# Cross attention with three score banks and two task banks, projections of keys and queries placed ahead of the second maxima, and the packed output copied behind its values

## The chip, the cores and the metric

One core of a Trainium2 chip runs the whole program. The metric is the device time of one execution in microseconds (us), lower is better. The times below come from three executions; the profile comes from one more.

## The reference, cut to what matters

Eight batches of 512 tokens with 256 features pass a gated cross attention (16 heads of 16 features, keys and values from a context of 512 x 128), then a self attention and a mixture of experts. Only the first of the three stages has its work reordered here.

```python
x = x + tanh(g_xattn) * cross(layernorm(x), ctx, ctx, Wq, bq, Wk, bk, Wv, bv, Wo, bo)
# in cross, for every batch, 16 heads, d_k = 16:
scores = einsum('bhqd,bhkd->bhqk', qh, kh) / sqrt(16)
attn = softmax(scores, axis=-1)
out = einsum('bhqk,bhkd->bhqd', attn, vh)          # then concat @ Wo + bo
x = x + tanh(g_ffn) * ffn(layernorm(x))            # self attention, then 8 experts, top 2
```

## The kernel before, in words

**Stages.** `cross_stage` runs the cross attention over 8 batches: a first body, a hardware loop over batches 1 to 6, and a last body that already starts the self attention (`self_stage`), which is followed by the experts (`expert_stage`). Each engine has its own instruction stream, and the order in it is written by hand; semaphores tie the streams.

**Precision by splitting.** Keys, queries and row maxima are kept as a high and a low part (ScalarE writes the high part, VectorE the low part: `k_hi`, `k_lo`, `q_hi`, `q_lo`, `m_hi`, `m_lo`). The parts are stacked along the contraction in `k_slab` and `q_slab`, by DMA. Four heads are a pack. `load_pack(b, p)` (L259) is nine DMAs on the queue of SyncE: six for the keys, then, when the queries are split, three. `load_max(n, p)` (L279) is four small DMAs that put the negated row maxima into rows 96 to 99 of `q_slab`, so that the scores of the exponentials come out with the maximum subtracted.

**Units.** A batch is 16 units k: pack p = k // 4, block of 128 keys or queries c = k % 4. For each of four h, TensorE computes the scores for the row maxima of a pack two packs ahead (`max_scores`, L637, matmul L650; in units 0 to 3 pack 2 of this batch, in 4 to 7 pack 3, in 8 to 11 pack 0 of the next batch, in 12 to 15 pack 1) and the transposed scores of the current pack (`exp_scores`, L653, matmul L664). Behind h = 1 stands `weigh_values` (L667, L676) of the previous unit. VectorE takes the maxima (`row_maximum`, L529) out of `ps_s`, ScalarE the exponentials (L417) out of `ps_t`. The output of a pack gathers in `ps_o` and is copied by ScalarE (`copy_o`, L423).

**Banks.** PSUM has 8 banks here: `ps_s` 2, `ps_t` 2, `ps_o` 1, `ps_m` 3. S number i of a pack takes bank i % 2 and waits until the maximum that last read it is done. The same 8 banks are lent to the later stages under other names.

**Tasks.** All other matmuls of the cross attention are tasks that share `ps_m` in turn: X (normalized x transposed), K, Q, V (projections of the next batch), O (packed output of the batch before transposed), T (its normalized form transposed), W (projection by Wo), m (row maxima transposed; task m i concerns maxima tile 4b + i + 1). `TASKS` (L189) puts each in a unit and a place: A, which is between S1 and T1 for TensorE and behind the first exponential for ScalarE, or B, behind the unit. VectorE does its part of a task late (`tasks_before`, L219): of a B task of unit k behind the second maximum of unit k + 1, of an A task behind the fourth maximum of its unit. Before it writes, a task waits until its bank's previous task is read (`freed`, L225; `before`, L231). The tasks take the banks in their order, index % M_BANKS.

**SyncE's queue in a body**, in order: x and context of the next batch, `load_max(4b+1)`, `load_pack(b, 3)`, x again for the residual, `load_max(4b+2)`, `load_pack(b+1, 0)`, store of the result, `load_max(4b+3)`, `load_pack(b+1, 1)`, `load_max(4b+4)`, `load_pack(b+1, 2)`. The wait of an entry holds all behind it.

Of the kernel before, what the change touches and what calls it, by code (L numbers as in the profile page):

```python
# [18 lines left out]
B = 8  # L19
T = 512  # L20
# [8 lines left out]
PACKS = 4  # L29
HP = HEADS // PACKS  # L30
SLABS = HEADS // 2
S_BANKS, T_BANKS, M_BANKS = 2, 2, 3
A_AT, PV_AT = 1, 1
LN_EPS = 1e-5
RMS_EPS = 1e-6
# [34 lines left out]
Y_DEPTH = 4  # L70
Y_BUFS = 4
GROUP = 8


def cross_stage(nc, ctx, banks, side, where, x, ctxT, g_xattn, wq, bq, wk, bk, wv, bv, wo, bo, identity, key_rows, x1):
# [104 lines left out]
    def one(ap, b):  # L180
# [5 lines left out]

    TASKS = {(0, "A"): [("m", 0)], (0, "B"): [("O", 0)], (1, "A"): [("O", 1)],  # L189
# [5 lines left out]
    NORM_AT = 2  # L195
    FRONT, TAIL = "XKQV", "OTW"

# [44 lines left out]
    def sync(sp):  # L242
        def load_x(b, first=False):
            if not first:
                sp.wait_ge(xn_ready, QT * b)
            sp.dma_start(xt[:, :, :], one(x_v, b)).then_inc(x_loaded, 16)
            if not first:
                sp.wait_ge(v_done, 2 * b)
            sp.dma_start(ctx_sb[:, :], ctxT[bass.ds(b, 1)].rearrange("o p t -> p (o t)")).then_inc(ctx_loaded, 16)

        load_x(0, True)
        for dst, src in ((wk_sb, wk), (bk_sb, bk)):
            sp.dma_start(dst[:, :], src).then_inc(k_consts, 16)
        for dst, src in ((ident, identity), (bq_sb, bq)):
            sp.dma_start(dst[:, :], src).then_inc(q_consts, 16)
        sp.dma_start(wq_sb[:, :, :], wq.rearrange("(h p) n -> p h n", p=P)).then_inc(q_consts, 16)
        side["gate load"](sp)

        def load_pack(b, p, first=False):  # L259
            if first and p == 0:  # L260
                sp.wait_ge(slabs_set, 2)
            if p == 0:
                for split in (k_hi_ready, k_lo_ready):
                    sp.wait_ge(split, 2 * b + 2)
            if not first:
# [12 lines left out]

        def load_max(n, p, first=False):  # L279
            sp.wait_ge(m_hi_ready, n + 1)  # L280
            sp.wait_ge(m_lo_ready, n + 1)
            if not first:
                sp.wait_ge(st_ready, 16 * n - 48)
            for r, m in ((96, m_hi), (98, m_lo)):
                for i in range(2):
                    sp.dma_start(q_words[r:r + 2, 2 * p + i, :], m[2 * i:2 * i + 2, :].bitcast(F32))\
                      .then_inc(m_loaded[p % 2], 16)

        def body(b, first=False, last=False):
            if not last:  # L290
                load_x(b + 1)
            load_max(4 * b + 1, 1, first)
            if last:
                side["loads"](sp)
            if not first:
                load_pack(b, 3)
                sp.wait_ge(xbias_ready, b - 1)
                sp.dma_start(x_res[:, :, :], one(x_v, b - 1)).then_inc(xres_loaded, 16)
            load_max(4 * b + 2, 2, first)
            if not last:  # L300
                load_pack(b + 1, 0)
            if not first:
                sp.wait_ge(x1_ready, 2 * b)
                sp.dma_start(one(x1_v, b - 1), x1_sb[:, :, :]).then_inc(x1_stored, 16)
            load_max(4 * b + 3, 3, first)
            if not last:
                load_pack(b + 1, 1)
                load_max(4 * b + 4, 0)
                load_pack(b + 1, 2)

        for p in range(PACKS):
            load_pack(0, p, True)
        load_max(0, 0, True)
        body(0, first=True)
        with sp.Fori(1, B - 1) as b:
            body(b)
        body(B - 1, last=True)
        sp.wait_ge(xbias_ready, B - 1)
        sp.dma_start(x_res[:, :, :], one(x_v, B - 1)).then_inc(xres_loaded, 16)
# [64 lines left out]
    def scalar(act):  # L384
# [40 lines left out]
        def body(b, first=False, last=False):  # L425
            for k in range(16):
# [2 lines left out]
                    task(*t)  # L429
                for h in range(1, HP):  # L430
                    exp(b, k, h, first)
                if k % 4 == 0 and k > 0:
                    copy_o(b, k // 4 - 1, first)
                if k == 0 and not first:
                    copy_o(b - 1, 3, True)
                for t in tasks(b, k, "B", first, last):
                    task(*t)
                if last:
# [24 lines left out]
    def vector(dve):  # L463
# [59 lines left out]
        def row_maximum(n, par, c, t, first=False):  # L523
            i = 4 * c + t
            dve.wait_ge(s_ready, 16 * n + i + 1)
            if i == 0 and not first:
                dve.wait_ge(m_turned, n - 1)
            ps = first_bank(i) if first else ps_s[:, i % S_BANKS, :]
            dve.tensor_reduce(row_max[:, par, t, c:c + 1], ps, AX.X, ALU.max).then_inc(max_done, 1)  # L529

        def body(b, first=False, last=False):
# [46 lines left out]
    def tensor(pe):  # L578
# [58 lines left out]
        def max_scores(n, p, c, t, b, first=False):  # L637

            i = 4 * c + t
            if i == 0:  # L640
                pe.wait_ge(pack_loaded[p], PACK_LOAD * (b + 1))
            ps = first_bank(i) if first else ps_s[:, i % S_BANKS, :]
            if first:
                if n > 0 or i >= 4:
                    pe.wait_ge(max_done, 16 * n + i - 4 + 1)
            else:

                last = i - S_BANKS if i >= S_BANKS else i + (16 - i - 1) // S_BANKS * S_BANKS - 16
                pe.wait_ge(max_done, 16 * n + last + 1)
            pe.matmul(ps, q_slab[0:96, 2 * p + c // 2, t * P:(t + 1) * P],  # L650
                      k_slab[0:96, HP * p + c, :], start=True, stop=True).then_inc(s_ready, 1)

# [93 lines left out]
def self_stage(nc, ctx, banks, cross, side, place, late, x1, g_ffn, g1, wqT, wkvT, woT, g2, wrT, identity, key_rows,  # L746
# [52 lines left out]
    ps_p, ps_m = x_t, x_m[:, 0, :]  # L799

    def score_bank(v, a):
        return x_s[:, a, :] if v % 2 == 0 else x_m[:, 1 + a, :]

    consts = sem("consts")
    gp_set = sem("gp_set")
# [401 lines left out]
    def tensor(pe, k=None, had=None):  # L1207
# [73 lines left out]
        def scores(b, u, lo=0):  # L1281
# [5 lines left out]
                pe.wait_ge(q_ready, 2 * (b + n) + hp + 1)  # L1287
            past(pe, exp_done, 2 * g - 2)
            if lo > 0:
                for s, v in [cross["over"]["scores"]] if u == 5 else held[1] + held[2] if u == 6 else []:  # L1290
                    pe.wait_ge(s, v)
            for a in range(2):
                half = slice(KC * a, KC * a + KC)
                pe.matmul(score_bank(v, a), q_sb[half, hp, t * P:(t + 1) * P], (kv, k_up)[a][half, :],  # L1294
# [40 lines left out]
        elif k in SIDE:  # L1335
            if k == min(SIDE):
                pe.wait_ge(consts, 16 * 6)
                for bank in range(3):
                    held[bank] = cross["freed"](*had[bank])
            task(*SIDE[k], 0, held[0])  # L1340
            held[0] = [freed(*SIDE[k], 0)]
# [197 lines left out]
def expert_stage(nc, ctx, banks, late, ident, route, place, x_moe, base, w13T, w2T, steps, upto, tile_ids, blank, rows_x, rows_y,  # L1539
# [37 lines left out]

    x_s, x_t, o_bank, x_m = banks
    ps_h = (x_s, x_t)
    y_banks = (x_m[:, 1, :], x_m[:, 2, :], o_bank[:, :], x_m[:, 0, :])  # L1580
    ps_x, ps_t = x_t[:, 0, 0:D], x_t[:, 1, 0:D]
    x_first = (o_bank[:, 0:D], x_m[:, 0, 0:D])

# [768 lines left out]
```

## Time and profile before

| | |
|---|---|
| median of 3 executions | 1264.49 us (1262.3 to 1266.15) |
| the profiled execution | 1268.27 us, its span 1266.4 us |
| TensorE matmuls busy | 1143.2 us, 90% |
| VectorE busy | 907.8 us, 72% |
| ScalarE busy | 685.3 us, 54% |
| GpSimd busy | 330.0 us, 26% |
| granted TensorE clock, mean | 0.965 of full speed |

The cross attention fills roughly the first half of the span. S is L650, T is L664 in what follows. "PEld" is TensorE's weight load, which the profile lists apart and which runs ahead of the matmul; a wait is mostly seen at it. A matmul that starts on an idle array shows a start about 0.1 us early and so a longer duration. In the timeline a number of equal instructions in a row is merged (x4), and a bracket gives the idle time before and what ended it.

### The profile page before, as it was taken

The page shows a single profiled execution, that of the slowest core. Times are in us where ns is not written, and L with a number is a line of the kernel's source. Part 1 is how long each engine was busy: PE and PEld are TensorE (multiplying, and loading weights), DVE is VectorE, ACT ScalarE, POOL GpSimd, SP SyncE. Part 2 cuts the span into 40 slices and gives each one's busy share as a digit, 9 for nine tenths or more (in the row PEclk, how much of TensorE's full clock was granted, in tenths as well). Part 3 has the DMA queues.
Part 4 walks back from the last instruction along what each step waited for, and adds up shares of the span by engine and source line. Part 5 has one row for each costly group of instructions (what it writes and reads, how often), then busy time and mean ns, then how long its engine had stood idle before and what let it go on. Part 6 is the DMA issues. An engine that isn't in the chain of part 4 may idle for free.

```text
span 1266.4 us, 23928 instructions
## 1 busy us (share of the span) xinstructions
PE 1143.2 (90%) x6640; PEld 727.7 (57%) x6641; DVE 907.8 (72%) x2076; ACT 685.3 (54%) x1531; POOL 330.0 (26%) x544
## 2 busy tenths in 40 slices
PE   4899999999999999979889999999988889999970
PEld 2454545545454545534356666666667778888860
DVE  3877778786867778665467888888875756666656
ACT  2266666565566666556646666666664424444430
POOL 2000101010100101004334347563443204444440
PEclk8699999999999999999999999999999999999995
DMA  4413332233313332242002452345457523333329
GB/s 108 95 27 76 68 74 69 61 92 67 83 51 75 67 85 58 59 108 72 34 18 108 143 185 104 136 165 177 143 169 281 179 56 103 98 100 100 100 91 374
DMA packets 68822, 134.82 MB, mean 106 GB/s; under 512 B 13216, under 2 KB 37152, under 8 KB 68768
## 3 DMA queue, kind: packets, MB, share of 16 engines
q1 hardware_dynamic: 60096, 110.87, 30.4%
q0 software_dynamic: 6528, 17.90, 4.0%
q10 hardware_dynamic: 2144, 5.38, 1.2%
q8 instruction: 28, 0.46, 0.1%
q14 instruction: 26, 0.21, 0.1%
HBM read 61.16 MB, written 40.98 MB: 81 GB/s over the span
## 4 chain that ended last, share of the span: by engine, by line
PE 72%; DVE 13%; ACT 5%; issue 4%; DMA 4%; SPq 1%; POOL 0%; DVEq 0%; ACTq 0%; POOLq 0%
PE at_ps_s L650 10%; PE at_ps_o L676 9%; PE at_ps_s L2019 8%; DVE xa_row_max L529 7%; PE at_ps_t L664 7%; PE at_ps_o L1277 4%; PE at_ps_t L1263 3%; PE at_ps_m L2007 3%; PE at_ps_m L593 2%; PE at_ps_m L1239 2%; PE at_ps_m L1227 2%; PE at_ps_m L626 2%; PE at_ps_s L1294 2%; DMA mo_y_in<-rows_y_scratch 2%; PE at_ps_m L1294 1%
## 5 line engine op out<-in xcount | busy, mean ns | idle before, releaser
L529 DVE TENSOR_REDUCE xa_row_max<-at_ps_s 128x1 f32<-128x512 f32 x496 | 319.2, 685 | 139.1 <-PE at_ps_s L650 138.0
L417 ACT ACTIVATE xa_probs<-at_ps_t 128x512 f32<-128x512 f32 x512 | 285.2, 597 | 184.5 <-PE at_ps_t L664 183.5
L650 PE MATMUL at_ps_s<-xa_k_slab,xa_q_slab 96*128 96x512 f32 x496 | 236.9, 480 | 15.4 <-DMA xa_q_slab<-xa_q_lo 6.9
L664 PE MATMUL at_ps_t<-xa_q_slab,xa_k_slab 100*128 100x512 f32 x512 | 211.6, 417 | 0.4 <-ACT xa_probs L417 0.4
L650 PEld LDWEIGHTS at_ps_s<-xa_k_slab,xa_q_slab 96*128 96x128 f32 x496 | 95.3, 193 | 172.7 <-DVE xa_row_max L529 140.3
L676 PE MATMUL at_ps_o<-xa_probs,xa_v_aug 128*32 128x512 f32 x1024 | 137.2, 608 | 1.0 <-ACT xa_probs L417 0.9
L336 POOL TENSOR_TENSOR xa_tick<-xa_tick 128x1 f32<-128x1 f32 x40 | 9.6, 239 | 446.1 <-PE at_ps_o L676 373.7
L664 PEld LDWEIGHTS at_ps_t<-xa_q_slab,xa_k_slab 100*128 100x128 f32 x512 | 97.8, 192 | 24.5 <-ACT xa_probs L417 12.5
L1791 ACT ACTIVATE mo_s_act<-at_ps_s 128x256 f32<-128x256 f32 x72 | 27.6, 384 | 102.7 <-PE at_ps_s L2019 102.7
L1530 POOL DMA_INDIRECT rows_x_scratch<-ro_x_rows,mo_slots x64 | 71.8, 1123 | 19.4 <-issue 19.4
L1742 POOL DMA_INDIRECT rows_y_scratch<-mo_stage,mo_dest_u x72 | 70.9, 985 | 16.4 <-issue 8.5
L1263 PEld LDWEIGHTS at_ps_t<-xa_ident,sa_probs 128*128 128x128 f32 x512 | 60.4, 145 | 24.2 <-issue 13.8
L1263 PE MATMUL at_ps_t<-xa_ident,sa_probs 128*128 128x128 f32 x512 | 69.4, 280 | 4.7 <-DVE sa_probs L1144 4.7
L1913 DVE TENSOR_TENSOR mo_h_full<-mo_s_act,at_ps_s 128x256 f32<-128x256 f32 x72 | 30.3, 421 | 56.4 <-ACT mo_s_act L1791 56.4
L1277 PE MATMUL at_ps_o<-sa_pT,sa_values 128*64 128x128 f32 x1024 | 70.6, 280 | 0.0
L1144 DVE TENSOR_SCALAR sa_probs<-sa_probs,sa_r_inv 128x512 f32<-128x512 f32 x128 | 61.6, 524 | 2.3
L2019 PE MATMUL at_ps_s<-mo_w_hi,mo_x_hi 128*128 x144 | 57.7, 401 | 5.8 <-DVE mo_x_lo L1886 4.5
L1079 ACT COPY sa_pT<-at_ps_t 128x512 f32<-128x512 f32 x64 | 37.4, 584 | 46.5 <-PE at_ps_t L1263 43.4
L972 POOL TENSOR_TENSOR sa_tick<-sa_tick 128x1 f32<-128x1 f32 x87 | 18.1, 213 | 167.1 <-DVE sa_mv L1118 110.3
L1277 PEld LDWEIGHTS at_ps_o<-sa_pT,sa_values 128*64 128x64 f32 x1024 | 55.1, 138 | 11.2 <-issue 8.3
L1179 DVE COPY sa_pT<-at_ps_t 128x512 f32<-128x512 f32 x64 | 43.7, 683 | 18.7 <-PE at_ps_t L1263 18.0
L2019 PE MATMUL at_ps_s<-mo_w_lo,mo_x_hi 128*128 x144 | 57.0, 396 | 0.0
(232 smaller groups left out, 2423.1 us busy)
## 6 DMA issues: line engine op xcount, KB each, us to landing
mo_x_tiles<-rows_x_scratch SPq DMA_DIRECT2D x72, 129.0 KB, 2.1
xa_k_slab<-xa_k_hi SPq DMA_DIRECT2D x128, 64.0 KB, 2.4
xa_q_slab<-xa_q_hi SPq DMA_DIRECT2D x64, 128.0 KB, 2.4
ro_x_rows<-sa_xn SPq DMA_DIRECT2D x16, 512.0 KB, 4.1
mo_y_in<-rows_y_scratch SPq DMA_DIRECT2D x16, 512.0 KB, 8.7
mo_stage<-in_w13T SPq DMA_DIRECT2D x9, 512.0 KB, 3.3
xa_xt<-in_x SPq DMA_DIRECT2D x8, 512.0 KB, 3.2
xa_k_slab<-xa_k_lo SPq DMA_DIRECT2D x64, 64.0 KB, 2.3
```

Source lines behind the costliest of these rows:

```text
L417: act.activation(probs[:, i % 8, :], ps_t[:, i % T_BANKS, :], ACT.Exp, scale=DK ** -0.5).then_inc(exp_done, 1)
L529: dve.tensor_reduce(row_max[:, par, t, c:c + 1], ps, AX.X, ALU.max).then_inc(max_done, 1)
L650: pe.matmul(ps, q_slab[0:96, 2 * p + c // 2, t * P:(t + 1) * P], k_slab[0:96, HP * p + c, :], start=True, stop=True).then_inc(s_ready, 1)
L664: pe.matmul(ps_t[:, i % T_BANKS, :], k_slab[0:100, HP * p + h, c * P:(c + 1) * P], q_slab[0:100, 2 * p + h // 2, :], start=True, stop=True ...
L676: mm = pe.matmul(ps_o[32 * j:32 * j + 32, :], v_aug[:, c, HP * p + j, :], probs[:, (HP * k + j) % 8, :], start=(c == 0), stop=(c == QT - 1 ...
L1144: dve.tensor_scalar(probs[:, v % 4, a, :], probs[:, v % 4, a, :], r_inv[:, a:a + 1], None, ALU.mult)\
L1179: dve.tensor_copy(pT[:, u % 2, 1, :, :].rearrange("p c q -> p (c q)"), ps_p[:, 1, :]).then_inc(p_copied[1], 1)
L1263: mm = pe.transpose(ps_p[:, a, c * P:(c + 1) * P], probs[:, u % 4, a, c * P:(c + 1) * P], ident[:, :])
L1277: mm = pe.matmul(ps_o[KC * a:KC * a + KC, t * P:(t + 1) * P], values[:, c, :], pT[:, v % 2, a, c, :], start=(c == 0), stop=(c == QT - 1), ...
L1530: pool.indirect_dma_start(rows_x, bass.IndirectOffsetOnAxis(ap=slots[:, j, t:t + 1], axis=0), x_rows[:, j, t, :], None).then_inc(scattered ...
L1742: pool.indirect_dma_start(rows_y, bass.IndirectOffsetOnAxis(ap=dest_u[:, n:n + 1], axis=0), tile_y(n), None)\
L2019: mm = pe.matmul(ps_h[0][:, u % 2, :], x[:, 0, u % 2, h * P:(h + 1) * P], w[:, bass.ds(values[u + 2] + h * 2 * F, 2 * F)], start=(n == 0), ...
```

## The change

The score banks become three (`S_BANKS`), the task banks two (`M_BANKS`). The sixteen S of a pack take banks 0, 1, 2 in turn, except the last, which takes bank 1. Nine tasks move by half a unit to two units (K1, X0, X1, Q1, V0, V1 and the maxima tasks m1, m2, m3), so that no place holds two tasks. `load_pack(b + 1, 0)` is issued ahead of `load_max(4b + 2)`. `copy_o` stands behind the second exponential of a unit instead of the fourth. The self attention and the experts take a bank of `x_s` where they had the third of `x_m`.

```diff
-S_BANKS, T_BANKS, M_BANKS = 2, 2, 3
+S_BANKS, T_BANKS, M_BANKS = 3, 2, 2
+S_AT = [0, 1, 2] * 5 + [1]
+def held_by(banks, i):
+    return next(j for j in range(i - 1, i - 1 - len(banks), -1) if banks[j % len(banks)] == banks[i])
...
-    TASKS = {(0, "A"): [("m", 0)], (0, "B"): [("O", 0)], (1, "A"): [("O", 1)],
-             (1, "B"): [("O", 2)], (2, "A"): [("O", 3)], (2, "B"): [("K", 0), ("X", 0)],
-             (3, "B"): [("X", 1), ("m", 1)], (4, "B"): [("Q", 0), ("K", 1)], (5, "B"): [("Q", 1)],
-             (6, "A"): [("T", 0)], (6, "B"): [("T", 1)], (7, "A"): [("W", 0)],
-             (7, "B"): [("W", 1), ("m", 2)], (8, "A"): [("V", 0)], (8, "B"): [("V", 1)],
-             (11, "B"): [("m", 3)]}
+    TASKS = {(0, "A"): [("m", 0)], (0, "B"): [("O", 0)], (1, "A"): [("O", 1)], (1, "B"): [("O", 2)],
+             (2, "A"): [("O", 3)], (2, "B"): [("K", 0)], (3, "A"): [("K", 1)], (3, "B"): [("X", 0)],
+             (4, "A"): [("X", 1)], (4, "B"): [("Q", 0)], (5, "A"): [("Q", 1)], (5, "B"): [("m", 1)],
+             (6, "A"): [("T", 0)], (6, "B"): [("T", 1)], (7, "A"): [("W", 0)], (7, "B"): [("W", 1)],
+             (8, "A"): [("m", 2)], (8, "B"): [("V", 0)], (9, "A"): [("V", 1)], (12, "A"): [("m", 3)]}
...
-            load_max(4 * b + 2, 2, first)
             if not last:
                 load_pack(b + 1, 0)
+            load_max(4 * b + 2, 2, first)
...
                 for h in range(1, HP):
                     exp(b, k, h, first)
-                if k % 4 == 0 and k > 0:
-                    copy_o(b, k // 4 - 1, first)
-                if k == 0 and not first:
-                    copy_o(b - 1, 3, True)
+                    if h == PV_AT and k % 4 == 0 and k > 0:
+                        copy_o(b, k // 4 - 1, first)
+                    if h == PV_AT and k == 0 and not first:
+                        copy_o(b - 1, 3, True)
...
-            ps = first_bank(i) if first else ps_s[:, i % S_BANKS, :]
+            ps = first_bank(i) if first else ps_s[:, S_AT[i], :]
...
-                last = i - S_BANKS if i >= S_BANKS else i + (16 - i - 1) // S_BANKS * S_BANKS - 16
-                pe.wait_ge(max_done, 16 * n + last + 1)
+                pe.wait_ge(max_done, 16 * n + held_by(S_AT, i) + 1)
...
-        return x_s[:, a, :] if v % 2 == 0 else x_m[:, 1 + a, :]
+        return x_s[:, a, :] if v % 2 == 0 else (x_s[:, 2, :], x_m[:, 1, :])[a]
...
-    y_banks = (x_m[:, 1, :], x_m[:, 2, :], o_bank[:, :], x_m[:, 0, :])
+    y_banks = (x_s[:, 2, :], x_m[:, 1, :], o_bank[:, :], x_m[:, 0, :])
```

## Rows read from the trace of the kernel before

**Rows 1.** The page's groups: line, engine, operation, count; busy, mean; idle before, releaser.

```profile
L650 PEld LDWEIGHTS at_ps_s<-xa_k_slab,xa_q_slab 96*128 96x128 f32 x496 | 95.3, 193 | 172.7 <-DVE xa_row_max L529 140.3
```

**Rows 2.** Waits of one batch (269.5 to 340.6): total, times, longest.

```profile
PEld at_ps_s L650 <- DVE xa_row_max L529: 18.7, 31, 1.3
```

**Rows 3.** Timeline of a plain unit: start, us, engine, instruction, idle before.

```profile
312.75 0.50 PE L650 MATMUL at_ps_s<-xa_k_slab,xa_q_slab 96*128 96x512 f32 x1
...
313.08 0.39 PE L664 MATMUL at_ps_t<-xa_q_slab,xa_k_slab 100*128 100x512 f32 x1
...
313.51 1.08 ACT L417 ACTIVATE xa_probs<-at_ps_t 128x512 f32<-128x512 f32 x2 [1.05 <-PE at_ps_t L664]
...
314.02 0.19 PEld L650 LDWEIGHTS at_ps_s<-xa_k_slab,xa_q_slab 96*128 96x128 f32 x1 [0.52 <-DVE xa_row_max L529]
...
314.96 0.40 PE L664 MATMUL at_ps_t<-xa_q_slab,xa_k_slab 100*128 100x512 f32 x1
...
315.29 1.07 PE L676 MATMUL at_ps_o<-xa_probs,xa_v_aug 128*32 128x512 f32 x8
...
316.29 0.50 PE L650 MATMUL at_ps_s<-xa_k_slab,xa_q_slab 96*128 96x512 f32 x1
```

**Rows 4.** Chain of waits, 262 to 300: start, us on the chain, instruction.

```profile
282.82 0.43 PE at_ps_s L650
283.26 0.23 PE at_ps_t L664
...
283.96 1.72 PE at_ps_m L593 x4
285.68 0.86 PE at_ps_m L598 x2
...
294.84 0.44 PE at_ps_m L619 x4
```

**Rows 5.** Timeline of the batch's head, units 0 to 3.

```profile
264.16 0.50 PE L650 MATMUL at_ps_s<-xa_k_slab,xa_q_slab 96*128 96x512 f32 x1
...
265.90 0.67 DVE L497 SCALAR_TENSOR_TENSOR xa_m_lo<-at_ps_m,xa_m_hi 4x512 fp32r<-4x512 f32 x1
...
266.55 0.66 PE L613 MATMUL at_ps_m<-xa_ident,xa_o_pack 128*128 128x128 f32 x4 [1.19 <-ACT xa_o_pack L423]
...
276.48 0.42 DVE L511 TENSOR_TENSOR xa_o_tok<-at_ps_m,xa_r_sum 128x256 f32<-128x256 f32 x1
...
278.03 0.74 DVE L492 SCALAR_TENSOR_TENSOR xa_k_lo<-at_ps_m,xa_bk,xa_k_hi 128x512 fp32r<-128x512 f32 x1
```

**Rows 6.** Timeline: T3 of unit 6 and S2 of unit 8.

```profile
294.44 0.39 PE L664 MATMUL at_ps_t<-xa_q_slab,xa_k_slab 100*128 100x512 f32 x1
...
305.27 0.50 PE L650 MATMUL at_ps_s<-xa_k_slab,xa_q_slab 96*128 96x512 f32 x1
```

**Rows 7.** Timeline around m3's low part and pack 2; landing of L276's DMAs.

```profile
320.24 0.67 DVE L497 SCALAR_TENSOR_TENSOR xa_m_lo<-at_ps_m,xa_m_hi 4x512 fp32r<-4x512 f32 x1
...
320.62 0.50 PE L650 MATMUL at_ps_s<-xa_k_slab,xa_q_slab 96*128 96x512 f32 x1
...
328.85 0.59 SPq L276 DMA_DIRECT2D xa_q_slab<-xa_q_lo  x1
...
DMA to landing us min/median/max: 2.3/2.4/2.4
```

**Rows 8.** Timeline: weight load of S0 of unit 0, this batch and the next.

```profile
261.46 0.19 PEld L650 LDWEIGHTS at_ps_s<-xa_k_slab,xa_q_slab 96*128 96x128 f32 x1 [0.52 <-DVE xa_row_max L529]
...
332.52 0.19 PEld L650 LDWEIGHTS at_ps_s<-xa_k_slab,xa_q_slab 96*128 96x128 f32 x1 [0.52 <-DVE xa_row_max L529]
```

**Rows 9.** Last batch: timeline of S behind pack 3; stretch with busy times, clock, DMA.

```profile
569.31 0.79 PE L650 MATMUL at_ps_s<-xa_k_slab,xa_q_slab 96*128 96x512 f32 x1 [5.31 <-DMA xa_q_slab<-xa_q_lo]
...
573.18 0.77 PE L650 MATMUL at_ps_s<-xa_k_slab,xa_q_slab 96*128 96x512 f32 x1
...
571.00:573.00 2.00, 2.00 (x9) 0.20 (x8) 1.27 (x2) 0.77 (x2) 2.00 (x4) 0.50 0.01 4
```

More of the change, by code:

```diff
@@ L641, in max_scores @@
                 pe.wait_ge(pack_loaded[p], PACK_LOAD * (b + 1))
-            ps = first_bank(i) if first else ps_s[:, i % S_BANKS, :]
+            ps = first_bank(i) if first else ps_s[:, S_AT[i], :]
             if first:
@@ L1289, in scores @@
             if lo > 0:
-                for s, v in [cross["over"]["scores"]] if u == 5 else held[1] + held[2] if u == 6 else []:
-                    pe.wait_ge(s, v)
+                for s, least in [cross["over"]["scores"]] if u == 5 else held[1] if u == 6 else []:
+                    pe.wait_ge(s, least)
             for a in range(2):
@@ L1337, in tensor @@
                 pe.wait_ge(consts, 16 * 6)
-                for bank in range(3):
+                for bank in range(M_BANKS):
                     held[bank] = cross["freed"](*had[bank])
```

## The prediction

> **Words used.** A batch of the cross attention is 16 units (k = 0 to 15). In a unit TensorE issues S0 T0 S1 T1 PV S2 T2 S3 T3: S are the scores whose maxima VectorE takes (L650, L529), T the transposed scores that ScalarE exponentiates (L664, L417), PV the weighing of the previous unit's values (L676). A task in place A stands between S1 and T1, in place B behind T3. All times are of batch 3 of the profiled execution.
>
> **What bounds the kernel now.** I read the page first: TensorE is 90% busy (the table above), and the one large idle item of its weight loads is that of S, waiting for VectorE's maxima [rows 1]. A batch takes 71.06 us (S0 of unit 0 at 261.46, of the next batch at 332.52 [rows 8]); six of the eight batches repeat it. The waits of one batch give S 18.7 us behind the maxima in 31 waits [rows 2]. Most of that is no loss: it is the time in which PV streams and the load of S2 could not be used. A plain unit in the timeline [rows 3] shows the rest. It takes 3.54 us (312.75 to 316.29). S0 is held 0.52 us by the maximum of S2; S1 is held likewise.
>
> What TensorE would need without waits comes from the chain of waits [rows 4]: S or T 0.23 to 0.24, S after PV 0.43, a transposing task (X, O, T, m) 0.44, a Q task 1.72, a K task 0.86, V as K, W as Q. With PV at 1.00 and 0.32 from T1 to PV [rows 3] a plain unit is 3.08 us. So a plain unit loses 0.46 us, and there are six or seven in a batch. Units with K, Q, W or V tasks already run at this rate.
>
> The head of the batch is different: from the maxima of unit 0 (S2 at 264.16) through m_lo, the statistics, the O normalizations and xn to the low half of K0 (278.03 to 278.77) VectorE has no pause worth naming [rows 5]. TensorE's visible wait in there, 1.19 us for the copied pack before O0 [rows 5], sits under this.
>
> **The change, part by part.**
>
> Three score banks. S0 and S1 need no longer wait for the maxima of S2 and S3 in the same breath. What is late next is the pair of T banks, which stay two. From T2's start (313.08) the exponentials run 313.51 to 314.59 [rows 3]; T0 of the next unit may load when the first is done (T2 + 1.03, matmul at + 1.12), T1 when the second is done (T2 + 1.51, matmul at + 1.60). Then 0.32 to PV, 1.00 to S2, 0.34 to T2: a plain unit becomes 3.26 us, a gain of 0.28, not 0.46. In the order S_AT entry 15 uses the bank of 13 and S1 of the next pack that of 15. There S1 waits as now: the maximum of S3 ends S2 + 1.82, S1 loads at + 1.88, and with the m task behind it S2 to S2 is 3.98 us.
>
> Two task banks. Each task now waits for the one two places before it. VectorE empties an A task only behind the unit's fourth maximum, so the next A task can be late. Four places matter, walked on the times of rows 3 to 5. K1 moves to (3, A) and waits for O3's normalization, which VectorE ends at 276.90 [rows 5]: K1 277.07, T1 277.94, S2 of unit 3 at 279.26. Its maxima and K1's low half (0.74) end at 281.75, so X1 in (4, A) starts at 281.9 in place of 281.4; S2 of unit 4 283.66; Q0 284.70 to 286.42; Q1 287.14 to 288.86; S2 of unit 5 290.18; m1 follows in place B. Q1's low half ends 292.66, so T0 in (6, A) starts at 292.8 in place of 292.4. From T3 of unit 6 (295.38) to S2 of unit 8 I take 9.95 us: today's 10.83 (294.44 to 305.27 [rows 6]) less V0 (0.88), which moves behind it. S2 of unit 8 comes at 305.33; today it comes at 305.27. So this stretch changes by +0.06 us although V0 left it: 0.9 us went into the new bank waits. The bound below is no such waits (-1.2), above the double (+1.3).
>
> The packed output. copy_o moves from behind the fourth exponential to behind the second. ScalarE would start it when PV ends (PV + 1.06) and end it at + 1.7; T2's data are ready at + 1.76, so it fills a hole that is there. It removes the 1.19 us wait before O0, but VectorE's chain above it stays: worth 0. Were it not moved, the T banks would pay its 0.59 us in four units of a batch.
>
> The SyncE queue. load_pack(b+1, 0), nine DMAs, goes ahead of load_max(4b+2), four DMAs. m1's low half comes in unit 6 at about 294.4; Q1's low half is ready at 292.7 and its three DMAs are issued by 294.5, so load_max is issued from 294.5 to 297 and lands near 299, ahead of T0 of unit 8 at 303: 0. If that slack of 4 us were gone, each us would be paid.
>
> The maxima tasks m2 and m3. This is the part that decides. m3 moves from (11, B) to (12, A). VectorE serves a B task behind the next unit's second maximum but an A task behind the fourth. Today m_lo of m3 ends at 320.91, 0.29 us after S2 of unit 12 starts (320.62) [rows 7]. In place A it ends as m0's does in unit 0: 264.16 to 266.57, that is S2 + 2.41 [rows 5]. Behind it SyncE has in order load_max(4b+4), load_pack(b+1, 2), the loads of x: from m_lo's end to the last pack DMA 7.94 us (320.91 to 328.85), landing 2.4 us later, at 331.25 [rows 7]. S0 of the next batch reads that pack, and today starts at 332.52 [rows 8], 1.27 us after it. After the change the pack lands at S2(12) + 2.41 + 7.94 + 2.4 = + 12.75, while TensorE wants it at S2(12) + 3 x 3.26 + 1.05 = + 10.83. TensorE waits 1.9 us there, in every batch. In slack: 1.27, less 2.12 for the later m_lo, less 1.07 for the faster units. From S0, 2.58 us without waits bring S2: S2(12) to S2(0) is 15.33, with some 0.1 to wake 15.4, against 14.60 today: **+0.8 us**.
>
> The same chain for m2, now in (8, A), and pack 1: S2(8) + 12.75 + 2.58 = 15.33 to S2(12); TensorE alone needs 4.84 (unit 9 with V0, V1) + 2 x 3.26 + 3.98 = 15.34. Today it is 15.35: a tie, 0.
>
> **Sum.** A steady batch: +0.06 + 0 + 0.8 = +0.9 us, six times 5.4. The first batch has no O, T and W tasks; its units 6 and 7 are plain and m2 no longer waits there, while its end pays the same +0.8: estimated -0.7. In the last batch the pack-3 load stands behind the next stage's loads on SyncE and TensorE waits 5.31 us for it at 569.31 [rows 9]; what units 0 to 3 gain is lost there, three plain units gain 0.28 each, m1 comes out of this wait into unit 5 (0.44): -0.4. The self attention and the experts only swap bank names, as many as before: 0. Total +4.3 us: 1268.27 us of the profiled execution becomes 1272.6, and the median of 1264.49, which lies 3.8 below it, 1268.8. About 0.3% (3.8 us) is what a measurement can tell from no change.
>
> **Rivals.**
> (1) The packs land in time, because the maxima tasks or the queue go faster than I read: then the batch is +0.06 and 0, and its last stretch 9.78 + 3.98 = 13.8 against 14.60: -0.8 a batch, with the first batch at -2.3: 1264.5 - 4.8 - 2.3 - 0.4 = 1257 us, **faster**. It needs the load chain to be 1.9 us shorter; but its thirteen issues stand back to back on one queue, so nothing in it can shrink; only m_lo could come earlier.
> (2) The bank waits of the head are smaller than walked (nothing in the trace has two task banks), and the pack wait stands: at the bound of -1.2 a batch 1261.6; halfway 1265: **no change**.
> (3) The bank waits are double: 8 us more, 1277, **slower**.
> (4) The wait of 1.9 us becomes so long that the granted clock falls. After the wait of 5.31 us the clock is 0.50 for some 4 us [rows 9]: S0 to S2 take 3.87 us (569.31 to 573.18) in place of 2.58. Seven times 1.3 us or more: 1278 to 1282. The waits of 1.2 us in today's batches leave the clock at 1.00. The Trainium skill (TensorE: Matmul & The Clock Gate, "HAM oscillation — how this bites in real kernels") describes such a loop, in which a DMA wait in every turn puts the array back to half clock each time; by that rule this rival holds, by the rows it needs a wait nearer to 5 than to 2 us.
>
> **Chances.** Forecast (load chain binds, +1.5 to +8 us) 0.52; (1) 0.20; (2) 0.14; (3) 0.09; (4) 0.05. The forecast lies little above the limit of 3.8 us, so part of it counts as no change: slower 0.50, same 0.30, faster 0.20. The range must hold case (1) in part and (3) in part: 1257 to 1276. The forecast's own range is 1266 to 1272.5.
>
> **What would show it.** Right: in each batch a weight load of S (new L650) waiting near 2 us for the DMA into q_slab, seven times, directly before m0; plain units of 3.2 to 3.3 us in which T waits for the exponentials; O0 without its 1.19 us; K1, X1 and T0 waiting for VectorE; a batch of 72 us. Wrong: a batch below 70.5 us; no DMA wait at unit 0; plain units of 3.5 us (the third bank does nothing) or of 3.08.

## The result and the profile after

The changed kernel takes 1272.15 us (median of 16 executions, 1266.85 to 1281.48) where the kernel before takes 1264.16 us (16 executions beside it, 1262.3 to 1266.98). The ratio is 1.0069 [1.0057, 1.0081]: **slower**. By the medians that is 8.0 us. The profiled execution took 1281.48 us, the slowest of the 16, and its granted clock, 0.952, the lowest: the others lie between 0.953 and 0.965, the fastest of them, 1266.85 us, at 0.965, the clock of the kernel before. So a part of what follows is particular to this execution, and the text keeps it apart.

The page of the kernel after, with the lines that answer to [rows 1] and to the table of before (groups: busy, mean ns, idle before and releaser):

```profile
span 1279.6 us, 23942 instructions
...
PE 1156.7 (90%) x6640; PEld 734.3 (57%) x6641; DVE 903.5 (71%) x2076; ACT 687.8 (54%) x1531; POOL 329.8 (26%) x544
...
L657 PE MATMUL at_ps_s<-xa_k_slab,xa_q_slab 96*128 96x512 f32 x496 | 233.8, 474 | 23.2 <-DMA xa_q_slab<-xa_q_lo 22.1
...
L657 PEld LDWEIGHTS at_ps_s<-xa_k_slab,xa_q_slab 96*128 96x128 f32 x496 | 97.8, 197 | 160.2 <-DVE xa_row_max L538 74.2
...
L671 PEld LDWEIGHTS at_ps_t<-xa_q_slab,xa_k_slab 100*128 100x128 f32 x512 | 99.9, 196 | 49.9 <-ACT xa_probs L426 33.0
```

The waits of S that the profile puts down to the maxima are 74.2 us in all, against 140.3 in [rows 1]. That is no measure of the gain: the whole idle time before these weight loads is 160.2 us against 172.7, and what the third bank is worth is measured in experiment 7. T now waits 33.0 us for the exponentials (12.5 us before). And S, as a matmul, waits 22.1 us for the DMA that brings the low half of the queries; the waits say in how many places (total, times, longest):

```profile
PE at_ps_s L657 <- DMA xa_q_slab<-xa_q_lo: 22.1, 9, 7.1
```

Two of the nine, one in the start of the first batch and one before pack 3 of the last, are in the kernel before too (the second with 5.31 us in [rows 9], 7.1 us here); seven are new. Here is the timeline of the kernel after: S0 of unit 0 at the end of each of the seven batches, and between them the batch from 191.83 to 263.91, the one of this execution in which the clock stayed up (start, us, engine, instruction, idle before). Its times lie 69.76 us before those of the batch that the prediction walks.

```profile
118.17 0.49 PE L657 MATMUL at_ps_s<-xa_k_slab,xa_q_slab 96*128 96x512 f32 x1 [2.53 <-DMA xa_q_slab<-xa_q_lo]
...
191.83 0.49 PE L657 MATMUL at_ps_s<-xa_k_slab,xa_q_slab 96*128 96x512 f32 x1 [1.70 <-DMA xa_q_slab<-xa_q_lo]
...
194.40 0.50 PE L657 MATMUL at_ps_s<-xa_k_slab,xa_q_slab 96*128 96x512 f32 x1
...
235.53 0.50 PE L657 MATMUL at_ps_s<-xa_k_slab,xa_q_slab 96*128 96x512 f32 x1
...
243.68 0.50 PE L657 MATMUL at_ps_s<-xa_k_slab,xa_q_slab 96*128 96x512 f32 x1
...
245.09 0.19 PEld L671 LDWEIGHTS at_ps_t<-xa_q_slab,xa_k_slab 100*128 100x128 f32 x1 [0.42 <-ACT xa_probs L426]
...
247.01 0.50 PE L657 MATMUL at_ps_s<-xa_k_slab,xa_q_slab 96*128 96x512 f32 x1
...
251.00 0.50 PE L657 MATMUL at_ps_s<-xa_k_slab,xa_q_slab 96*128 96x512 f32 x1
...
252.74 0.67 DVE L506 SCALAR_TENSOR_TENSOR xa_m_lo<-at_ps_m,xa_m_hi 4x512 fp32r<-4x512 f32 x1
...
261.36 0.60 SPq L285 DMA_DIRECT2D xa_q_slab<-xa_q_lo  x1
...
261.80 0.40 PE L671 MATMUL at_ps_t<-xa_q_slab,xa_k_slab 100*128 100x512 f32 x1
...
263.91 0.49 PE L657 MATMUL at_ps_s<-xa_k_slab,xa_q_slab 96*128 96x512 f32 x1 [1.71 <-DMA xa_q_slab<-xa_q_lo]
...
337.39 0.79 PE L657 MATMUL at_ps_s<-xa_k_slab,xa_q_slab 96*128 96x512 f32 x1 [1.69 <-DMA xa_q_slab<-xa_q_lo]
...
412.15 0.61 PE L657 MATMUL at_ps_s<-xa_k_slab,xa_q_slab 96*128 96x512 f32 x1 [1.67 <-DMA xa_q_slab<-xa_q_lo]
...
485.76 0.49 PE L657 MATMUL at_ps_s<-xa_k_slab,xa_q_slab 96*128 96x512 f32 x1 [1.70 <-DMA xa_q_slab<-xa_q_lo]
...
559.00 0.68 PE L657 MATMUL at_ps_s<-xa_k_slab,xa_q_slab 96*128 96x512 f32 x1 [1.53 <-DMA xa_q_slab<-xa_q_lo]
```

The middle rows answer to [rows 3, 6, 7, 8]. S2 of unit 12 starts at 251.00; the low part of m3 ends at 252.74 + 0.67 = 253.41, 2.41 us behind it; the last DMA of pack 2 is issued at 261.36, 7.95 us later; S0 of the next batch starts at 263.91, 2.55 us after that. TensorE's last start before it is at 261.80, which leaves 2.11 us from start to start, of which one T takes 0.23. The batch takes 263.91 - 191.83 = 72.08 us, against 71.06 in [rows 8].

The other batches are longer, without a longer wait: S0 to S0 gives 73.66, 73.48, 74.76, 73.61 and 73.24. The stretches of the kernel after show why (us; busy of PE, PEld, DVE, ACT, POOL; then granted clock, DMA share, GB/s). The first two lines are of the undisturbed start at 191.83, the others of the start at 337.39:

```profile
190.30:191.30 1.00, 0.00 (x0) 0.00 (x0) 0.46 (x1) 0.48 (x1) 0.00 (x0) 1.00 0.69 156
193.30:194.30 1.00, 1.00 (x9) 0.16 (x8) 0.44 (x1) 0.90 (x2) 0.00 (x0) 1.00 0.59 225
335.90:336.90 1.00, 0.00 (x0) 0.00 (x0) 0.42 (x1) 0.45 (x1) 0.00 (x0) 1.00 0.69 152
336.90:337.90 1.00, 0.51 (x1) 0.51 (x2) 0.00 (x0) 0.00 (x0) 0.00 (x0) 0.69 0.80 217
337.90:338.90 1.00, 1.00 (x4) 0.52 (x3) 0.59 (x1) 0.17 (x1) 0.00 (x0) 0.50 0.88 346
...
342.90:343.90 1.00, 1.00 (x4) 0.69 (x3) 0.80 (x2) 0.53 (x1) 0.00 (x0) 0.50 0.00 0
344.90:345.90 1.00, 1.00 (x7) 0.60 (x6) 1.00 (x4) 0.60 (x1) 0.00 (x0) 1.00 0.00 0
```

At 337 the clock goes from 1.00 (2.4 GHz) to 0.50 (1.2 GHz) while S0 starts, and it is back by 345. The idle time before is the same as at 191, where nothing fell. In this execution the clock fell at six of the seven waits and stayed at 0.50 for 3.4 to 6.8 us. It need not fall with the wait itself: behind the starts at 263.91 and 485.76 S0 still runs at full speed (0.49 us), and the clock falls about 1.7 us after it. m0 to m0 the six batches sum to 441.3 us (119.07 to 560.33), against 6 x 71.07 = 426.4 before: +14.8, of which 6 x 1.0 = 6.0 is the wait less what the faster units gain, and 8.8 the clock. The span of the profiled execution grew by 13.2 us, 1.6 less than that. The m0 of the first of these batches comes 1.2 us earlier than before (119.07 against 120.23). The rest lies in the last batch and behind it: stretches from the last batch's m0 to its last T and from there to the end, first of the kernel before, then of the kernel after.

```profile
546.72:617.14 70.42, 62.22 (x302) 29.22 (x300) 34.75 (x75) 41.59 (x77) 25.45 (x53) 0.95 0.27 84
617.14:1266.40 649.26, 574.71 (x3942) 437.05 (x3940) 471.84 (x1278) 329.63 (x886) 256.15 (x374) 0.96 0.40 138
...
560.33:633.07 72.74, 64.34 (x302) 30.73 (x300) 34.59 (x75) 41.71 (x77) 25.46 (x53) 0.89 0.26 80
633.07:1279.60 646.53, 575.59 (x3942) 438.71 (x3940) 471.37 (x1278) 329.52 (x886) 255.86 (x374) 0.96 0.41 139
```

The last batch took 2.3 us more in this execution, at a clock of 0.89, and what follows it 2.7 us less. The self attention and the experts do the same work in every kernel here, and still they take from 641.5 us (experiment 5) to 649.3 us (the kernel before) in the fourteen profiles. A whole time or a mean clock therefore carries some microseconds that have nothing to do with the change; the length of a batch in the cross attention does not, and the experiments go by it first.

### The profile page after: what moved, and what is told of

The parts are those of the page before. It is cut to its first block, busy times and chain, and to the rows that moved or that the text cites. A ratio compares the mean times of both kernels' runs of the same rounds, so it can differ in the third digit from the quotient of the medians.

```text
span 1279.6 us, 23942 instructions
## 1 busy us (share of the span) xinstructions
PE 1156.7 (90%) x6640; PEld 734.3 (57%) x6641; DVE 903.5 (71%) x2076; ACT 687.8 (54%) x1531; POOL 329.8 (26%) x544
## 4 chain that ended last, share of the span: by engine, by line
PE 69%; DVE 11%; DMA 6%; ACT 5%; issue 4%; SPq 4%; POOL 0%; DVEq 0%; ACTq 0%; POOLq 0%
PE at_ps_s L657 8%; PE at_ps_s L2026 8%; PE at_ps_o L683 8%; PE at_ps_t L671 7%; DVE xa_row_max L538 4%; PE at_ps_o L1284 4%; PE at_ps_s L1301 4%; PE at_ps_t L1270 3%; PE at_ps_m L1234 2%; PE at_ps_m L602 2%; PE at_ps_m L1246 2%; SPq L279 2%; PE at_ps_m L635 2%; DMA mo_y_in<-rows_y_scratch 2%; DMA xa_q_slab<-xa_q_lo 2%
## 5 line engine op out<-in xcount | busy, mean ns | idle before, releaser
L657 PE MATMUL at_ps_s<-xa_k_slab,xa_q_slab 96*128 96x512 f32 x496 | 233.8, 474 | 23.2 <-DMA xa_q_slab<-xa_q_lo 22.1
L671 PE MATMUL at_ps_t<-xa_q_slab,xa_k_slab 100*128 100x512 f32 x512 | 227.1, 448 | 1.1 <-DVE xa_row_max L538 0.4
L657 PEld LDWEIGHTS at_ps_s<-xa_k_slab,xa_q_slab 96*128 96x128 f32 x496 | 97.8, 197 | 160.2 <-DVE xa_row_max L538 74.2
L683 PE MATMUL at_ps_o<-xa_probs,xa_v_aug 128*32 128x512 f32 x1024 | 142.3, 629 | 0.9 <-ACT xa_probs L426 0.9
L1537 POOL DMA_INDIRECT rows_x_scratch<-ro_x_rows,mo_slots x64 | 71.3, 1114 | 19.4 <-issue 19.4
L1141 DVE TENSOR_REDUCE sa_neg_max<-at_ps_s 128x1 f32<-128x512 f32 x96 | 63.3, 682 | 16.2 <-PE at_ps_s L1301 11.7
L1301 PE MATMUL at_ps_s<-sa_kv,sa_q 64*128 64x512 f32 x128 | 72.7, 648 | 2.1 <-ACT sa_probs L1079 2.1
L1270 PEld LDWEIGHTS at_ps_t<-xa_ident,sa_probs 128*128 128x128 f32 x512 | 60.5, 145 | 23.9 <-issue 13.6
L1079 ACT ACTIVATE sa_probs<-at_ps_s,sa_neg_max 128x512 f32<-128x512 f32 x96 | 66.2, 693 | 3.1 <-DVE sa_neg_max L1141 3.1
```

Of the source, the lines that this page charges most:

```text
L671: pe.matmul(ps_t[:, i % T_BANKS, :], k_slab[0:100, HP * p + h, c * P:(c + 1) * P], q_slab[0:100, 2 * p + h // 2, :], start=True, stop=True ...
L683: mm = pe.matmul(ps_o[32 * j:32 * j + 32, :], v_aug[:, c, HP * p + j, :], probs[:, (HP * k + j) % 8, :], start=(c == 0), stop=(c == QT - 1 ...
L1079: act.activation(probs[:, v % 4, a, :], score_bank(v, a), ACT.Exp, bias=neg_max[:, v % 4, a:a + 1], scale=1.0, accum_out=r_sum[:, v % 4, a ...
L1270: mm = pe.transpose(ps_p[:, a, c * P:(c + 1) * P], probs[:, u % 4, a, c * P:(c + 1) * P], ident[:, :])
L1537: pool.indirect_dma_start(rows_x, bass.IndirectOffsetOnAxis(ap=slots[:, j, t:t + 1], axis=0), x_rows[:, j, t, :], None).then_inc(scattered ...
```

## The experiments

Batches are measured from one m0 to the next (L617) in each kernel's profile, where S0 stands 0.8 us ahead. Each time is a median, and each ratio is to the kernel before run beside it: 1264.89 us for the first four, 1264.76 for the next four, 1263.06 for the last four.

### 1. Pack 2 ahead of the maxima of m3

```diff
 # SyncE's queue
-                load_max(4 * b + 4, 0)
                 load_pack(b + 1, 2)
+                load_max(4 * b + 4, 0)
```

> The change as it is, but SyncE issues load_pack(b+1, 2) ahead of load_max(4b+4). Theory (the changed kernel is late because pack 2 is queued behind m3's low part, and loses more because the granted clock falls behind that wait): no wait of S for the DMA at unit 0, a steady batch of 70.2 to 70.4 us, mean clock back at 0.965, 1257 us (-0.6% against before). Rival A (the waits at the two task banks make it late): the batch stays at 72 us or more and the time at 1268 or above. Rival B (the clock falls for another reason): no DMA wait, but a clock of 0.955 to 0.96 and 1260 to 1263.

1258.37 us, ratio 0.9942 [0.9925, 0.9959]: faster than both kernels. The timeline of this kernel shows the queue and two m0; the last line, a stretch over the batches, shows the clock:

```profile
187.55 0.60 PE L617 MATMUL at_ps_m<-xa_ident,xa_row_max 128*4 128x128 f32 x4
...
248.32 0.59 SPq L285 DMA_DIRECT2D xa_q_slab<-xa_q_lo  x1
249.17 1.25 SPq L295 DMA_DIRECT2D xa_q_slab<-xa_m_hi  x2
...
258.15 0.60 PE L617 MATMUL at_ps_m<-xa_ident,xa_row_max 128*4 128x128 f32 x4
...
100.00:540.00 440.00, 428.48 (x2122) 221.72 (x2114) 329.58 (x602) 275.94 (x501) 39.66 (x96) 1.00 0.31 72
```

The pack's last DMA is issued 9.8 us before m0, and the seven waits are gone (9.9 us of DMA waits in 2 places are left). A batch is 258.15 - 187.55 = 70.60, 1.5 us below the undisturbed 72.08. So the order of two lines in SyncE's queue carries the whole loss and more: 1272.15 - 1258.37 = 13.8 us by the medians, 16 by the ratios (1.0069 less 0.9942). Seven times 1.5 is 10.4, which leaves 3 to 6 for the clock that fell with the waits. The mean clock did not come back to 0.965 as expected: it is 0.960 to 0.968, and 0.960 with 1261.01 us in the profiled execution, which is what rival B names. But the clock is at 1.00 over all steady batches here; its low stretches lie in the start, the last batch and behind it.

### 2. m3 back in its old place

```diff
-... (12, "A"): [("m", 3)]}
+... (11, "B"): [("m", 3)]}
```

> The change with m3 back in (11, B). Theory: m3's low part ends about 2 us earlier against unit 12, so the pack lands before it is wanted; TensorE pays about 0.8 us in front of m3 for the last maximum of unit 11 instead. A batch of 70.6 to 70.8 us, clock 0.965, 1259 to 1260 us. Rival A (task banks): no change from the changed kernel, 1268 or more.

1261.11 us, ratio 0.9972 [0.9956, 0.9989], batches of 70.93. The half unit by which m3 moved is what makes the pack late. It is 0.33 us a batch slower than experiment 1; there m3's transposes are seen to wait 0.68 us for a maximum, which they do not in place A.

### 3. The wait filled with other matmuls

TensorE's stream, behind unit 15 of all batches but the last; the matmuls write a task bank that nobody reads then:

```diff
+                if k == 15 and not last:
+                    pe.wait_ge(v_new_ready, 2 * b + 4)
+                    for h in range(DH):
+                        pe.matmul(ps_m[:, 0, :], wq_sb[:, h, 0:P], xnT[:, h, :], start=(h == 0), stop=(h == DH - 1))
```

> The change with the cost of one Q task (two products of 512 columns in plain float32, 1.72 us, result unused) added behind unit 15, in the time in which TensorE waits for pack 2. Theory: the wait of 2.1 us is filled but for 0.3 us, the pack comes when it came, the batch stays at 72.1 us; the clock no longer falls, so the mean clock is 0.965 or above and the time 1267 to 1268, 4 to 5 us below the changed kernel although it does more work, with little spread. Rival B (the clock falls for another reason than the idle wait): 1272 as the changed kernel, or more.

1270.07 us (1267.61 to 1274.09), ratio 1.0037 [1.0016, 1.0059]. The filling matmuls and the S0 behind them in the timeline:

```profile
186.90 0.39 PE L671 MATMUL at_ps_t<-xa_q_slab,xa_k_slab 100*128 100x512 f32 x1
187.13 1.88 PE L709 MATMUL at_ps_m<-xa_xnT,xa_wq 128*128 128x512 f32 x4
188.99 0.50 PE L657 MATMUL at_ps_s<-xa_k_slab,xa_q_slab 96*128 96x512 f32 x1
```

They take up the wait (1.86 us from L709 to S0), and a stretch over all seven starts shows the clock at 1.00:

```profile
100.00:550.00 450.00, 438.19 (x2143) 226.44 (x2143) 329.58 (x602) 275.43 (x501) 39.66 (x96) 1.00 0.30 69
```

Every batch now takes 72.07 us but the last, 71.93: with no idle array, no batch of 73 or 74 is left, and the wait itself still costs its +1.0. That ties the longer batches to the idle time. The shorter time is less than expected: 2.1 us by the medians, 4.0 by the ratios (1.0069 less 1.0037), and the two intervals just touch. The mean clock, expected at 0.965 or above, is 0.959 to 0.963: the falls in the stages behind are still in it. One execution of this kernel took 1274.09 us; where, only a profile of it could say.

### 4. m3 half a unit later

```diff
-... (12, "A"): [("m", 3)]}
+... (12, "B"): [("m", 3)]}
```

> The change with m3 half a unit later still, in (12, B). Theory: m3's low part comes behind the second maximum of unit 13, so pack 2 lands some 1.1 us later and TensorE idles about 3 us at unit 0; +1 us a batch from the chain and a clock that falls every time (+1.4 to 2.7 us each): 1279 to 1286 us, clock 0.95. Rival A: no change from 1272.

1285.72 us, ratio 1.0167 [1.0143, 1.0191]. The wait grows by 1.2 us. In the timeline of this kernel, one of the starts at half clock and then the next start, with the stretch of its batch:

```profile
193.05 0.79 PE L657 MATMUL at_ps_s<-xa_k_slab,xa_q_slab 96*128 96x512 f32 x1 [2.88 <-DMA xa_q_slab<-xa_q_lo]
...
197.77 0.80 PE L657 MATMUL at_ps_s<-xa_k_slab,xa_q_slab 96*128 96x512 f32 x1
...
268.52 0.50 PE L657 MATMUL at_ps_s<-xa_k_slab,xa_q_slab 96*128 96x512 f32 x1 [2.92 <-DMA xa_q_slab<-xa_q_lo]
...
268.50:341.00 72.50, 68.22 (x340) 35.64 (x340) 52.99 (x97) 43.88 (x80) 6.35 (x15) 1.00 0.30 69
```

S0 to S2 takes 4.72 us here (197.77 - 193.05), 2.57 at full clock (194.40 - 191.83 in the kernel after). Batches take 73.25 to 75.67 us, where 72.07 + 1.2 = 73.3 would be the wait alone. Of the 13.6 us over the changed kernel seven waits make 8.5. The clock was expected to fall every time. It fell at six of the seven starts; behind the wait of 2.92 us at 268.52 it stayed at 1.00, and that is the batch of 73.25 us.

### 5. The kernel before, with only copy_o moved

The edit of copy_o in the change's diff, alone in the kernel before.

> The kernel before with copy_o alone moved behind the second exponential. Theory (the wait before O0 lies under VectorE's chain): the wait of 1.19 us is gone and the batch stays at 71.07 us, 1264 to 1265 us. Rival: the wait was on the path, a batch of 69.9 and 1256.

1264.28 us, ratio 0.9998 [0.9988, 1.0009], batches of 71.07: worth nothing. O0, which stood 1.19 us in [rows 5], now starts without a wait, and m_lo and what hangs on it is where it was. The timeline of this kernel:

```profile
263.98 0.58 ACT L423 COPY xa_o_pack<-at_ps_o 128x512 f32<-128x512 f32 x1
...
264.88 0.60 PE L613 MATMUL at_ps_m<-xa_ident,xa_o_pack 128*128 128x128 f32 x4
...
265.58 0.67 DVE L497 SCALAR_TENSOR_TENSOR xa_m_lo<-at_ps_m,xa_m_hi 4x512 fp32r<-4x512 f32 x1
```

### 6. Experiment 1 with copy_o back behind the fourth exponential

The same edit reversed, in the kernel of experiment 1.

> The change with load_pack(b+1, 2) first (batch 70.59 us), and copy_o back behind the fourth exponential. Theory: ScalarE is 0.59 us late for the next unit's first exponential; units 0, 4 and 8 hide it behind a B task or VectorE's chain, unit 12 does not: +0.4 us a batch, 71.0 us, 1261. Rival (with two T banks every copy is paid): +2 us a batch, 1273. Rival (the move is worth nothing): 1258.

1257.73 us, ratio 0.9943 [0.9927, 0.996], batches of 70.71: the move is worth 0.11 us a batch, nothing that the time shows. The 0.59 us that the T banks were to pay in four units do not appear; O0 again waits, 1.18 us in the timeline of this kernel, under VectorE's chain:

```profile
332.01 0.59 ACT L432 COPY xa_o_pack<-at_ps_o 128x512 f32<-128x512 f32 x1
...
332.66 0.66 PE L622 MATMUL at_ps_m<-xa_ident,xa_o_pack 128*128 128x128 f32 x4 [1.18 <-ACT xa_o_pack L432]
```

### 7. Experiment 1 with two score banks and two task banks

```diff
-S_AT = [0, 1, 2] * 5 + [1]
+S_AT = [0, 1] * 8
```

> The change with load_pack(b+1, 2) first, but the S products use two of the three score banks; the tasks keep two. What the third score bank is worth: plain units back from 3.33 to 3.54 us and S1 waits in the head; theory +1.5 us a batch, 72.1 us, 1268. If it were worth nothing: 1258.

1264.19 us, ratio 1.0005 [0.9992, 1.0018], batches of 71.58. The third score bank is worth 71.58 - 70.60 = 1.0 us a batch.

### 8. Experiment 1 with the banks of before: two score, three task

```diff
-S_BANKS, T_BANKS, M_BANKS = 3, 2, 2
-S_AT = [0, 1, 2] * 5 + [1]
+S_BANKS, T_BANKS, M_BANKS = 2, 2, 3
+S_AT = [0, 1] * 8
...
```

The later stages get their bank names of before back with it.

> The change with load_pack(b+1, 2) first, but banks as before: two for scores, three for tasks, in the new order of tasks and queue. What the third task bank is worth against the run with two and two: theory 1.2 us a batch (the waits of K0, K1, X1 and T0), so a batch of 70.9 us and 1261. If the task banks cost nothing: as the run with two and two, 1268. If they cost double: 69.7 us, 1252.

1257.11 us, ratio 0.9942 [0.9926, 0.9959], batches of 70.39. The third task bank is worth 71.58 - 70.39 = 1.2 us, a little more than the score bank. The swap of banks is about a draw: 70.60 with it, 70.39 without.

### 9. Packs 1 and 2 both ahead of their maxima

```diff
-            load_max(4 * b + 3, 3, first)
             if not last:
                 load_pack(b + 1, 1)
-                load_max(4 * b + 4, 0)
+            load_max(4 * b + 3, 3, first)
+            if not last:
                 load_pack(b + 1, 2)
+                load_max(4 * b + 4, 0)
```

> As the run with load_pack(b+1, 2) first, and load_pack(b+1, 1) ahead of load_max(4b+3) too. Theory: pack 1 was a tie with TensorE's own pace in the sum, and S1 of unit 12 waits for a maximum anyway, so nothing is left to win: 70.5 to 70.6 us a batch, 1258. Rival: the tie hides a wait, 70.2 us and 1256. Slower (70.9 and more) if the maxima of pack 3, now loaded last, come late for T0 of unit 12; I count 1.6 us of slack.

1256.79 us, ratio 0.9953 [0.9935, 0.9971], batches of 70.60, the same as in experiment 1. So nothing behind m2 was late: the tie held.

### 10. Both packs first, and the tasks spread

```diff
-             (2, "A"): [("O", 3)], (2, "B"): [("K", 0)], (3, "A"): [("K", 1)], (3, "B"): [("X", 0)],
-             (4, "A"): [("X", 1)], (4, "B"): [("Q", 0)], (5, "A"): [("Q", 1)], (5, "B"): [("m", 1)],
-             (6, "A"): [("T", 0)], (6, "B"): [("T", 1)], (7, "A"): [("W", 0)], (7, "B"): [("W", 1)],
-             (8, "A"): [("m", 2)], (8, "B"): [("V", 0)], (9, "A"): [("V", 1)], (12, "A"): [("m", 3)]}
+             (2, "A"): [("O", 3)], (2, "B"): [("K", 0)], (3, "B"): [("K", 1)], (4, "A"): [("X", 0)],
+             (4, "B"): [("X", 1)], (5, "A"): [("Q", 0)], (5, "B"): [("Q", 1)], (6, "A"): [("m", 1)],
+             (6, "B"): [("T", 0)], (7, "A"): [("T", 1)], (7, "B"): [("W", 0)], (8, "A"): [("W", 1)],
+             (8, "B"): [("m", 2)], (9, "B"): [("V", 0)], (10, "B"): [("V", 1)], (12, "A"): [("m", 3)]}
```

> As the run with packs 1 and 2 first, three score and two task banks, and the tasks of units 3 to 10 shifted so that no A task that VectorE empties is followed by the next A task (K1 in 3B, X0 4A, X1 4B, Q0 5A, Q1 5B, m1 6A, T0 6B, T1 7A, W0 7B, W1 8A, m2 8B, V0 9B, V1 10B). Theory: the waits of K1, X1 and T0 go (0.3 to 0.5 us each): 69.5 to 69.8 us a batch, 1251 to 1253. If they were hidden anyway: 70.6 and 1258.

1255.74 us (1253.89 to 1257.49), ratio 0.9938 [0.9918, 0.9957]. A steady batch falls to 69.43 us; in the timeline of this kernel:

```profile
187.95 0.60 PE L618 MATMUL at_ps_m<-xa_ident,xa_row_max 128*4 128x128 f32 x4
...
257.39 0.60 PE L618 MATMUL at_ps_m<-xa_ident,xa_row_max 128*4 128x128 f32 x4
```

Gone are the waits that the profile of experiment 9 shows before K1 (0.34 us at its weight load), X1 (0.24) and W0 (0.48 at its weight load); T0 still waits 0.21 in place of 0.24. That the 1.17 us a batch are made of these is likely, but not shown. Of the 6 x 1.17 = 7 us that six batches gain on experiment 9 the time keeps 1: the first batch takes 65.92 us from m0 to m0 where experiment 9 takes 63.98, and from the last batch's m0 to its last T 74.3 us pass in place of 69.3, in part because the clock there is 0.91 in place of 0.95. It has the lowest time of the study, though its interval overlaps those of experiments 1, 6, 8 and 9.

### 11. The shifted tasks with the banks of before

The task table of experiment 10 in the kernel of experiment 8. Against what was written ahead of the run, its queue is that of experiment 8: only pack 2 stands ahead of its maxima, pack 1 still behind those of m2.

> The same shifted tasks and queue with two score and three task banks. Theory: with three task banks there are no such waits to remove, and two score banks make every unit without a B task 3.54 us, so 70.4 us a batch or a little more, 1257: behind the run with three score banks and the same tasks. If the banks do not matter: equal to it.

1276.26 us, ratio 1.0121 [1.0104, 1.0137], batches of 71.3 to 74.1: a miss. m2 is half a unit later here and pack 1 waits behind it, so the same stall turns up at unit 12, here one of seven such starts in the timeline; behind four of them the clock fell:

```profile
322.40 0.49 PE L657 MATMUL at_ps_s<-xa_k_slab,xa_q_slab 96*128 96x512 f32 x1 [2.05 <-DMA xa_q_slab<-xa_q_lo]
```

It compares no banks. It shows the mechanism a second time, at another pack, from the half unit by which another maxima task moved.

### 12. The changed kernel once more

No edit, for a second profile of the same program.

> The changed kernel again, as it is, for the spread. Theory: the idle of 2.1 us at unit 0 stands in each of seven places in every execution, and where the granted clock stays up a batch is 72.07 us again; in which batches it falls differs from execution to execution. Median 1271 to 1273, and executions with a lower mean clock are the longer ones. Rival: all batches are equal within one execution and another cause spreads the times.

1271.55 us, ratio 1.0082 [1.0054, 1.0111]. Four batches take 72.04 to 72.07 us, the first 73.49 and the last 73.32. Of the stretches below the first lies around an undisturbed start, the other two around and behind the start at 478.94:

```profile
184.00:194.00 10.00, 8.31 (x47) 4.01 (x40) 5.42 (x10) 5.77 (x11) 1.53 (x6) 1.00 0.63 157
472.00:482.00 10.00, 8.32 (x44) 3.41 (x36) 5.47 (x9) 5.43 (x11) 1.05 (x4) 0.92 0.64 157
482.00:492.00 10.00, 9.03 (x48) 5.10 (x48) 8.55 (x25) 5.02 (x9) 1.95 (x5) 0.91 0.16 27
```

There are seven waits of 1.55 to 1.92 us shown, and the clock falls behind two of them, the first and the sixth. Over the 16 executions of the section on the result, those with a lower mean clock are the longer ones, as expected: 0.952 and 0.953 go with 1281.48 and 1277.33 us, 0.965 with 1266.85 and 1268.65.

## Why the prediction was right, and what it missed

The forecast was 1268.8 us, slower; measured were 1272.15, and +8.0 us against +4.3. That is at the upper edge of the forecast's own range (1266 to 1272.5), and it is there with the help of a term that the sum held at 0, the clock. Direction and main mechanism were right; that the time still lies in the range is in part luck. Point by point:

- **The load chain of pack 2** (S2(12) + 12.75 against + 10.83, a wait of 1.9 us, +0.8 a batch): right. m_lo ends 2.41 us behind S2(12) as walked, the chain takes 7.95 where 7.94 was read, S0 starts at + 12.91. The reason given against rival (1), that only an earlier m_lo could help since the thirteen issues stand back to back, overlooked their order: experiment 1 leaves m_lo where it is and takes the pack out from behind it. The wait is there seven times, directly before m0. Experiments 1, 2, 4 and 11 show that it is this chain: earlier pack, earlier m3, later m3, and the same at pack 1.
- **The steady batch** (71.06 to 72.0): 72.07 without the clock. The first batch's -0.7 was too small: the next m0 comes 1.2 us (119.07) and, in experiment 12, 2.2 us (118.03) earlier than at 120.23. From the last batch's m0 to its last T (-0.4) it is 69.6 us in experiment 12 against 70.4.
- **The head of the batch** (+0.06): right as a sum, which leaves no room for rivals (2) and (3). S2(0) to S2(8) took 41.13 us, forecast 41.17, and S2(8) to S2(12) 15.47 against 15.33. Experiments 7 and 8 price what was balanced there: the third score bank gives 1.0 us a batch, the task bank given up costs 1.2. The waits stand in part elsewhere than walked: in the batch from 191.83, 0.49 and 0.46 us before O2 and O3, 0.18 before K0, 0.25 each before X1 and T0, and only 0.34 at K1's weight load.
- **The plain unit** (3.54 to 3.26): 3.33, 243.68 to 247.01. T does wait for the exponentials, as was said, at 245.09 for 0.42 us.
- **copy_o, the swap on SyncE ahead of load_max(4b+2), the tie at pack 1**, each put at 0: experiment 5 shows 0 for the first, experiment 9 for the third. The second was not tried alone; no wait for it appears. The price that copy_o would have had unmoved, 0.59 in four units, was wrong: 0.11 a batch.
- **Rival (1)**, packs in time: not so in the changed kernel, but its 1257 us is near what the kernel gives once they are (1258.37 in experiment 1). Its batch was to be 0.8 below 71.06; it is 0.46 below.
- **The step that failed** is the clock, rival (4), held at 0.05 and priced at 0 in the sum, because "it needs a wait nearer to 5 than to 2 us". It can fall with no more than the 1.9 us forecast: at six of seven waits in one profiled execution, at two of seven in another, for 1.2 to 2.7 us each. Without these falls the sum comes out: experiment 3, where the wait is filled, is +4.7 us by its ratio (1.0037), with an interval from 2.0 to 7.5, and the fastest executions differ by 1266.85 - 1262.3 = +4.55, both against +4.3. The median lies 3.7 above the forecast, and two or three falls would make that up. How many a median execution has is not shown, and what experiment 3 gave back in time, 2 to 4 us, fits but is not sharp. The page of the Trainium skill named in the prediction (TensorE: Matmul & The Clock Gate, "HAM oscillation — how this bites in real kernels") says that a DMA wait in each turn of a loop puts the array back to half clock each time. The waits in its loop are about 3 to 5 us, so the page did not by itself speak for this rival at 1.9 us, as the prediction reads it. These runs agree in kind, with waits of 1.7 us shown, but not in each turn: six of seven in one execution, two of seven in the other, and a wait of 2.92 us without a fall in experiment 4.

Open is why one wait of 1.7 us is followed by a fall and the next, of the same length, is not.

## What to carry to other kernels

When a task moves by half a unit, follow its result not only to who reads it but into the queue whose next entry waits for it: here a low part 2.1 us later on VectorE held nine transfers that were long ready, and putting the ready load ahead of the waiting one was worth more than all banks together. An idle time of 2 us on TensorE that comes back in every turn is to be priced with the clock in it, from nothing to as much again, and one profiled execution does not tell which. The length of the part that was changed, read in each profile, told 0.1 us apart here, where the time of a whole execution moved by several microseconds for reasons in other stages.

## What the hardware showed that was not expected

- The granted clock fell to 0.50 after 1.7 us of shown wait, about 2.1 us between the last start before it and S0, and stayed there 3.4 to 6.8 us; the same wait in the same execution left it at 1.00 (190 to 194 us), and so did one of 2.92 us in experiment 4. The price was 1.2 to 2.7 us a batch.
- The spread of one program grew with these waits: 14.6 us between the fastest and the slowest of 16 executions, against 4.7 for the kernel before beside them (7.5 in its 17 executions beside experiments 1 to 4).
- Matmuls whose result nobody reads were cheaper than idle time: they occupy TensorE for 1.86 us in each batch of experiment 3, and the median is 2.1 us lower (the intervals of the two ratios just touch).
